# Softmax division of an attention stage moved from ScalarE to small DMAs and a VectorE reciprocal

## The chip, the cores and the metric

One Trainium2 chip, all 8 cores, each with one of eight independent sequences. The metric is device time in microseconds of the slowest core, the median of several runs.

## What is computed

For each core x is [4096, 1024]. The layer is `x + attention(xn) + ffn(xn)` with `xn = layernorm(x)`:

```python
allowed = (j % 4 == 0) | (abs(i - j) <= 8)            # 1024 strided keys, and a band
scores = where(allowed, q * sigmoid(us) @ k.T / sqrt(64), -inf)   # 16 heads of 64
out = softmax(scores) @ v @ o_w + o_b
r = sigmoid(xr @ W_r.T); k = square(relu(xk @ W_k.T)); ffn = r * (k @ W_v.T)
# xr, xk: mixes of xn with the row before
```

The part that changes is the softmax's division: the weighted values of a head are divided by the sum of its exponentials.

## The kernel before

The sequence is worked in 8 tiles of 512 queries (NT). A first stage (to about 650 us in the profile) makes, tile by tile, the normalized and transposed x, keys, values and the feed-forward part, and puts x transposed (`xnT_scr`), band keys (`ktc_scr`), band values (`v_scr`) and the sum without attention (`y_scr`) in DRAM.

The attention stage then goes over 64 head pairs, p = 8 t + pr. A pair has nine steps (KINDS): eight groups of 128 strided keys and one band. In a step TensorE makes the scores of both heads, two steps ahead (`scores`, lines 721 and 728, two 64-row matmuls side by side), ScalarE takes the exponential of both (lines 600 and 603, 1024 columns), and TensorE weighs the values of the step before (`weigh`, line 736; `weigh_band`, line 750, after VectorE has masked the band, line 514). The value matrices carry a block of ones, so that each head's sums of exponentials stand in the other 64 partitions of the same PSUM bank.

Between these, TensorE works off "fills" of eight matmuls: the query projection of the next tile (line 684) and the output projection of the tile before (line 697). `pair_fills` gives each pair up to two: one taken whole after the first scores of the pair ("before"), one spread over the steps, one matmul a step ("spread"). Tiles 1 to 6 have 16 fills, two a pair; tiles 0 and 7 have 8. In tile 7 pair 0 has none, pair 1 two, the others one.

When a pair's weighing ends, VectorE copies the two PSUM banks (`take_weighed`, lines 489 and 490). ScalarE, after the third step of the next pair, divides (`divide`): Ln of either head's sums (lines 585 and 586) and one Exp of the negative (line 590), which is the reciprocal. VectorE multiplies (`scale_heads`, lines 496 and 497) in that same pair, behind the band mask and the evacuation of the "before" fill. After the last pair, TensorE makes the last tile's output projection (`last_output`, line 794): 42 matmuls that need pairs up to 62, six that need pair 63, and 16 more. All waits are semaphores written by hand, and the order on each engine is that of its function.

SyncE's queue carries all bulk loads of this stage: the band of keys and values of the next tile (lines 258 and 263), y (line 295) and x transposed (line 298). GpSimd's queue carries the output stores (line 354).

Of the kernel before, what the change touches and what calls it, by code (L numbers as in the profile page):

```python
# [35 lines left out]
def build_nc():  # L36
# [26 lines left out]
    def sem(name):  # L63
        return es.enter_context(nc.semaphore(name))
# [35 lines left out]
    qT = [xk, wfr[:, 0:4096]]  # L100
    ava = wfr[:, 4096:5120].bitcast(F32)
    avb = wfr[:, 5120:6144].bitcast(F32)
    lnd = wfr[:, 6144:7168].bitcast(F32)
    rec = wfr[:, 7168:8192].bitcast(F32)
    attnT = [wfv[:, 0:4096], wfv[:, 4096:8192]]
# [9 lines left out]
    def bank(b):  # L115
        return ps[:, b * 512:(b + 1) * 512]
# [51 lines left out]
    def q_fill(t, m):  # L168
        return m if t == 0 else (8 if t == 1 else 16 * (t - 1)) + m
# [40 lines left out]
    def x_count(n):  # L210

        return 16 if n <= 3 else 16 * ((n - 4) // 3 + 2)

    def sync_program(sp):
# [39 lines left out]

        def load_band(t):
            lo = 384 * t - 6
            s0, s1 = max(lo, 0), min(lo + 416, CK)
            sp.dma_start(out=bandk[t % 2].rearrange("p (i w) -> p i w", i=8)[:, :, s0 - lo: s1 - lo],
                         in_=ktc_scr[:, :, s0:s1]).then_inc(bk_ld[t % 2], 16)
            for c in range(4):  # L260
                vlo = 384 * t + 96 * c - 6
                v0, v1 = max(vlo, 0), min(vlo + 108, CK)
                sp.dma_start(out=bandv[t % 2][v0 - vlo: v1 - vlo, c * 1536:(c + 1) * 1536],
                             in_=v_scr[v0:v1, :]).then_inc(bv_ld[t % 2], 16)

        sp.wait_ge(xn_done, 4 * NT)
# [9 lines left out]
        sp.wait_ge(edge_set, 2)  # L276
        load_band(0)
# [3 lines left out]
        sp.wait_ge(y_done, 8 * NT)  # L281
        sp.wait_ge(gate_done, 8 * NT)
        for i in range(2):
            sp.wait_ge(y_st[i], 16 * 2 * NT)
        for t in range(NT):
            if t + 1 < NT:
                if t >= 1:
                    sp.wait_ge(av_ps, 8 * t)
                load_band(t + 1)
            if t >= 1:  # L290
                for f in range(4):
                    if t >= 2:
                        sp.wait_ge(o_st[f], 16 * (t - 1))
                    r = 4 * (t - 1) + f
                    sp.dma_start(out=yio[f], in_=y_scr[r * 128:(r + 1) * 128, :]).then_inc(y2_ld[f], 16)
            if t + 2 < NT:
                sp.wait_ge(fill_ps, q_fill(t + 1, 7) + 1)
                sp.dma_start(out=xnq[:], in_=xnT_scr[t + 2]).then_inc(xq_ld, 16)
        for f in range(4):
            sp.wait_ge(o_st[f], 16 * (NT - 1))  # L300
            r = 4 * (NT - 1) + f
            sp.dma_start(out=yio[f], in_=y_scr[r * 128:(r + 1) * 128, :]).then_inc(y2_ld[f], 16)

    def gpsimd_program(gp):
# [21 lines left out]
        for t in range(NT):  # L326
            if t == NT - 1:
# [5 lines left out]
                for i in range(3):  # L333
# [15 lines left out]
                     in_=o_w.rearrange("(i p) m -> p i m", p=128)).then_inc(wo_ld, 16)  # L349
        for t in range(NT):  # L350
            for f in range(4):
                gp.wait_ge(fill_evac, o_fill(t, 2 * f + 1) + 1)
                r = 4 * t + f
                gp.dma_start(out=out[r * 128:(r + 1) * 128, :], in_=yio[f]).then_inc(o_st[f], 16)  # L354
        for f in range(4):
            gp.wait_ge(o_st[f], 16 * NT)

    def vector_program(v):
# [126 lines left out]
        def take_weighed(p):  # L485
            v.wait_ge(av_ps, p + 1)
            if p >= 1:
                v.wait_ge(attn_done, 2 * p)
            v.tensor_copy(ava, bank(4)).then_inc(av_evac, 1)  # L489
            v.tensor_copy(avb, bank(5)).then_inc(av_evac, 1)  # L490
# [12 lines left out]
        for t in range(NT):  # L503
            which = 1 if t == 0 else (2 if t == NT - 1 else 0)
            mask = masks[0:108, which * 1024:(which + 1) * 1024]
            for pr in range(8):
# [11 lines left out]
                if p >= 1:  # L518
                    scale_heads(p - 1)
        take_weighed(NPAIR - 1)  # L520
        scale_heads(NPAIR - 1)
        for j in range(8):
            take_fill(o_fill(NT - 1, j))

    def scalar_program(a):
# [56 lines left out]
        def divide(p):  # L582

            a.wait_ge(av_evac, 2 * (p + 1))
            a.activation(lnd[0:64, :], ava[64:128, :], AF.Ln).then_inc(ln_done, 1)
            a.activation(lnd[64:128, :], avb[0:64, :], AF.Ln).then_inc(ln_done, 1)
            a.wait_ge(ln_done, 2 * (p + 1))
            if p >= 1:
                a.wait_ge(attn_done, 2 * p)
            a.activation(rec, lnd, AF.Exp, scale=-1.0).then_inc(rec_done, 1)  # L590

        for n in range(NSTEP):
# [8 lines left out]
            else:  # L601
                g = 0 if k == 0 else k - 1
                a.activation(pbuf[g % 4], src, AF.Exp).then_inc(e_done, 1)  # L603
            if k == 2 and p >= 1:
                divide(p - 1)
        divide(NPAIR - 1)

    def tensor_program(pe):
# [66 lines left out]
        def fill(n):  # L675
# [29 lines left out]
        def scores(n):  # L705
# [171 lines left out]
```

## Time and profile before

| | us |
|---|---|
| median of 3 runs (lowest to highest) | 1389.93 (1389.77 to 1390.7) |
| profiled execution, span of the slowest core | 1388.9 |
| spans of the eight cores | 1385.2 to 1388.9 |
| TensorE busy / ScalarE busy / VectorE busy | 1301.8 / 878.9 / 646.3 |
| granted clock of TensorE, mean of the cores | 0.98 |
| attention stage, pairs 0 to 63 by line 489 | 670.4 to 1364.3 |

The span goes from the first to the last instruction of a core; the runs' times hold about 1 us more around it. A busy TensorE is not one at its peak, as its matmuls are pipelined. "L603" is line 603. PEld is TensorE's loading of weights, beside its matmuls. The last columns of a view by stretches are the granted clock, the mean busy share of the 16 DMA engines, and GB/s.

### The profile page before, as it was taken

What the parts mean: (1) busy time and instruction counts of PE and PEld (TensorE: products, weight loads), DVE (VectorE), ACT (ScalarE), POOL (GpSimd) and SP (SyncE); (2) the same over time, 40 slices, a digit from 0 to 9 for tenths busy, and PEclk for the clock granted to TensorE, in tenths of its full rate; (3) what the DMA queues carried; (4) which work ended last, traced back from release to release, by engine and by line L of the source; (5) the groups of instructions that cost most, each with busy time, mean ns of one, the idle gap of its engine ahead of it and who ended that gap; (6) DMA issues with size and microseconds to landing.
All of it is one profiled execution on the core that took longest, in us unless ns stands there. A gap on an engine that the chain in (4) does not pass through costs nothing.

```text
span 1388.9 us, 20682 instructions; the slowest of 8 cores (1385.2 to 1388.9 us)
## 1 busy us (share of the span) xinstructions
PE 1301.8 (94%) x6912; PEld 523.3 (38%) x6912; DVE 646.3 (47%) x965; ACT 878.9 (63%) x1168; POOL 127.5 (9%) x112
## 2 busy tenths in 40 slices
PE   3559999999999999996999999999999999999996
PEld 1224444444444444442333333333333333333332
DVE  7513838383838383442333444444343344443433
ACT  1222424242424242421899999999999999999993
POOL 3101111111112020121000000000000000000000
PEclk9889999999999999998999999999999999999998
DMA  9994434343525261763505014142141221502212
GB/s 219 185 153 134 136 119 151 112 158 90 180 87 182 67 203 67 159 180 110 115 1 155 31 46 139 47 127 73 47 139 46 76 95 62 153 1 92 76 46 91
DMA packets 58396, 151.09 MB, mean 109 GB/s; under 512 B 4420, under 2 KB 22852, under 8 KB 56248
## 3 DMA queue, kind: packets, MB, share of 16 engines
q1 hardware_dynamic: 40760, 101.53, 23.6%
q0 software_dynamic: 17536, 48.24, 13.4%
q8 instruction: 61, 1.00, 0.3%
q14 instruction: 39, 0.32, 0.1%
HBM read 106.76 MB, written 57.67 MB: 118 GB/s over the span
## 4 chain that ended last, share of the span: by engine, by line
PE 82%; ACT 7%; DMA 6%; issue 2%; another core or an unknown queue 1%; DVE 1%; POOL 1%; SPq 0%; ACTq 0%; DVEq 0%; POOLq 0%
PE ps L623 37%; PE ps L736 16%; PE ps L728 10%; PE ps L684 7%; PE ps L697 6%; ACT W L603 6%; DMA W<-v_w 3%; PE ps L750 1%; PE ps L721 1%; DMA B<-x 1%; PE ps L794 1%; PE ps L614 1%; DMA y_scr<-B 1%; ACT W L600 1%
## 5 line engine op out<-in xcount | busy, mean ns | idle before, releaser
L603 ACT ACTIVATE W<-ps 128x1024 bf16<-128x1024 f32 x512 | 501.9, 1024 | 15.5 <-PE ps L728 7.4
L623 PE MATMUL ps<-W,B 128*128 128x512 bf16 x1536 | 340.5, 383 | 30.4 <-DMA W<-wv_t 14.4
L736 PE MATMUL ps<-W,vs 128*128 128x512 bf16 x1024 | 310.1, 385 | 1.5 <-ACT W L603 1.5
L623 PEld LDWEIGHTS ps<-W,B 128*128 128x128 bf16 x1536 | 150.8, 99 | 214.7 <-issue 40.1
L623 PE MATMUL ps<-B,W 128*128 128x512 bf16 x1024 | 228.0, 381 | 2.1 <-DVE B L392 1.6
L489 DVE COPY W<-ps 128x512 f32<-128x512 f32 x64 | 44.3, 692 | 382.1 <-PE ps L736 382.1
L684 PE MATMUL ps<-B,W 128*128 128x512 bf16 x512 | 152.2, 390 | 9.4 <-DVE B L477 6.0
L623 PEld LDWEIGHTS ps<-B,W 128*128 128x128 bf16 x1024 | 99.9, 98 | 121.4 <-issue 5.4
L579 ACT ACTIVATE B<-ps 128x512 f32<-128x512 f32 x64 | 38.2, 597 | 155.9 <-PE ps L623 155.9
L697 PE MATMUL ps<-W 128*128 128x512 bf16 x448 | 135.1, 381 | 0.0
L736 PEld LDWEIGHTS ps<-W,vs 128*128 128x128 bf16 x1024 | 63.6, 98 | 114.5 <-issue 93.5
L728 PE MATMUL ps<-B,kts 64*128 64x512 bf16 x512 | 98.9, 387 | 7.4 <-ACT W L603 6.7
L728 PE MATMUL ps<-W,kts 64*128 64x512 bf16 x512 | 98.7, 385 | 5.3 <-ACT W L603 4.8
L466 DVE TENSOR_TENSOR B<-B,ps 128x512 f32<-128x512 f32 x64 | 44.0, 687 | 121.2 <-PE ps L623 105.3
L320 POOL TENSOR_TENSOR B<-B,obrep 128x1024 f32<-128x1024 f32 x32 | 79.0, 2477 | 229.9 <-DMA B<-x 229.8
L572 ACT ACTIVATE B<-ps 128x512 bf16<-128x512 f32 x64 | 38.2, 597 | 74.7 <-PE ps L623 73.6
L354 POOL DMA_DIRECT2D out<-B x32 | 17.1, 533 | 709.4 <-DVE B L483 709.4
L684 PEld LDWEIGHTS ps<-B,W 128*128 128x128 bf16 x512 | 48.2, 99 | 72.5 <-issue 27.6
L444 DVE SCALAR_TENSOR_TENSOR B<-B,mum 128x512 bf16<-128x512 bf16 x64 | 71.0, 1179 | 0.0
L600 ACT ACTIVATE W<-ps 108x1024 bf16<-108x1024 f32 x64 | 66.1, 1032 | 5.8 <-PE ps L721 0.4
L471 DVE TENSOR_TENSOR B<-B 128x512 f32<-128x512 f32 x64 | 44.3, 693 | 54.6 <-POOL B L320 45.2
L455 DVE TENSOR_TENSOR B<-B 128x512 bf16<-128x512 bf16 x64 | 30.9, 484 | 80.8 <-ACT B L572 80.4
(67 smaller groups left out, 993.8 us busy)
## 6 DMA issues: line engine op xcount, KB each, us to landing
B<-x SPq DMA_DIRECT2D x64, 512.0 KB, 6.5
y_scr<-B POOLq DMA_DIRECT2D x32, 512.0 KB, 3.3
B<-y_scr SPq DMA_DIRECT2D x32, 512.0 KB, 13.7
out<-B POOLq DMA_DIRECT2D x32, 512.0 KB, 3.3
B<-v_scr SPq DMA_DIRECT2D x30, 324.0 KB
v_scr<-B SPq DMA_DIRECT2D x24, 384.0 KB, 2.5
xnT_scr<-B SPq DMA_DIRECT2D x8, 1024.0 KB, 11.7
B<-xnT_scr SPq DMA_DIRECT2D x8, 1024.0 KB, 4.8
```

Of the source, the lines that this page charges most:

```text
L320: gp.tensor_tensor(x2[r % 2], x2[r % 2], obrep[:], ALU.add).then_inc(ob_added, 1)
L444: v.scalar_tensor_tensor(xr[:, c], diff[:, c], mum1[:, i:i + 1], xnT[:, c], ALU.mult, ALU.add).then_inc(xr_done, 1)
L466: v.tensor_mul(sig[n % 2], sig[n % 2], bank(group_bank(40 * t + 24 + 2 * (2 * f + half) + 1))).then_inc(gate_done, 1)
L471: v.tensor_tensor(xh, xh, sig[n % 2], ALU.add).then_inc(y_done, 1)
L489: v.tensor_copy(ava, bank(4)).then_inc(av_evac, 1)
L600: a.activation(bp[p % 2][0:108, :], src[0:108, :], AF.Exp).then_inc(e_done, 1)
L603: a.activation(pbuf[g % 4], src, AF.Exp).then_inc(e_done, 1)
L623: inst = pe.matmul(bank(group_bank(n)), weights(i), moving(i), start=(i == 0), stop=(i == 7))
L684: inst = pe.matmul(bank(6 + n % 2), wq[:, i * 1024 + j * 128: i * 1024 + (j + 1) * 128], xnq[:, i * 512:(i + 1) * 512], start=(i == 0), st ...
L697: inst = pe.matmul(bank(6 + n % 2), attnT[t % 2][:, i * 512 + f * 128: i * 512 + (f + 1) * 128], wo[:, i * 1024 + half * 512: i * 1024 + ( ...
L728: inst = pe.matmul(bank(b + h), kts[rows, pr * 1024 + g * 128: pr * 1024 + (g + 1) * 128], qT[t % 2][rows, pr * 512:(pr + 1) * 512], start ...
L736: inst = pe.matmul(bank(4 + h), vs[:, g * 1536 + pr * 192 + 64 * h: g * 1536 + pr * 192 + 64 * h + 128], pbuf[g % 4][:, h * 512:(h + 1) * ...
```

## The change

For pairs 0 to 62 SyncE gathers each head's 512 sums from one partition into [128, 4] (two DMAs), VectorE takes the reciprocal of the [128, 8] tile (`invert_sums`), SyncE stores it to DRAM (`inv_scr`) and loads it back spread over 64 partitions for each head (two DMAs). VectorE scales a pair one pair later than before. `ava`, `avb` and `rec` have two buffers each. Pair 63 is still divided on ScalarE. Bulk loads of the attention stage, but for the first band and the first two x tiles, go to GpSimd's queue; y of a tile is loaded behind the stores of the tile before. In tile 7 the fills stand at pairs 2 to 7, two at pairs 2 and 3. The matmuls are the same.

```diff
+    inv_scr = nc.dram_tensor("inv_scr", [NPAIR, 2, 512], F32, kind="Internal").ap()
...
-        return (None, None) if pr == 0 else (first, first + 1) if pr == 1 else (first + pr, None)
+        if pr < 2:
+            return None, None
+        return (first + 2 * pr - 4, first + 2 * pr - 3) if pr < 4 else (first + pr, None)
...
     def sync_program(sp):
...
+        for p in range(NPAIR - 1):
+            i = p % 2
+            if p >= 2:
+                sp.wait_ge(inverted, p - 1)
+            for h, av in enumerate((ava, avb)):
+                row = 64 if h == 0 else 0
+                sp.wait_ge(av_evac, 2 * p + h + 1)
+                sp.dma_start(out=sums[i][:, 4 * h:4 * h + 4],
+                             in_=av[i][row:row + 1, :].rearrange("o (p j) -> o p j", j=4)
+                             ).then_inc(sums_ld[i], 16)
+            sp.wait_ge(inverted, p + 1)
+            sp.dma_start(out=inv_scr[p].rearrange("h (p j) -> p h j", j=4),
+                         in_=inverse[i].rearrange("p (h j) -> p h j", h=2)).then_inc(inv_st[i], 16)
+            sp.wait_ge(inv_st[i], 16 * (p // 2 + 1))
+            if p >= 2:
+                sp.wait_ge(attn_done, 2 * (p - 1))
+            for h in range(2):
+                sp.dma_start(out=rec[i][64 * h:64 * h + 64, :],
+                             in_=inv_scr[p, h:h + 1, :].broadcast_to((64, 512))).then_inc(rec_ld[i], 16)
...
     def gpsimd_program(gp):
...
+        load_band(gp, 1)
+        def load_y(t):
+            for f in range(4):
+                if t >= 1:
+                    gp.wait_ge(o_st[f], 16 * t)
...
+        load_y(0)
+        gp.wait_ge(fill_ps, q_fill(1, 7) + 1)
+        gp.dma_start(out=xnq[:], in_=xnT_scr[2]).then_inc(xq2_ld, 16)
+        for t in range(1, NT):
+            if t + 1 < NT:
+                gp.wait_ge(av_ps, 8 * t)
+                load_band(gp, t + 1)
+            if t + 2 < NT:
+                gp.wait_ge(fill_ps, q_fill(t + 1, 7) + 1)
+                gp.dma_start(out=xnq[:], in_=xnT_scr[t + 2]).then_inc(xq2_ld, 16)
+            store_out(t - 1)
+            load_y(t)
+        store_out(NT - 1)
...
     def vector_program(v):
...
+        def invert_sums(p):
+            v.wait_ge(sums_ld[p % 2], 32 * (p // 2 + 1))
+            if p >= 2:
+                v.wait_ge(inv_st[p % 2], 16 * (p // 2))
+            v.reciprocal(inverse[p % 2], sums[p % 2]).then_inc(inverted, 1)
...
                 if p >= 1:
-                    scale_heads(p - 1)
+                    invert_sums(p - 1)
+                if p >= 2:
+                    scale_heads(p - 2)
         take_weighed(NPAIR - 1)
+        scale_heads(NPAIR - 2)
         scale_heads(NPAIR - 1)
...
     def scalar_program(a):
...
-            if k == 2 and p >= 1:
-                divide(p - 1)
         divide(NPAIR - 1)
```

Three places in the order of the instructions follow. On ScalarE, one pair of a middle tile before (`W` holds the exponentials and, in lines 585 to 590, the copied values and their reciprocal):

```order
L603 ACTIVATE W<-ps 128x1024 [waits s_ps]
L585 ACTIVATE W<-W 64x512 [waits av_evac]
L586 ACTIVATE W<-W 64x512
L590 ACTIVATE W<-W 128x512 [waits ln_done,attn_done]
L603 ACTIVATE W<-ps 128x1024 [waits s_ps] x7
L600 ACTIVATE W<-ps 108x1024 [waits s_ps,band_masked]
```

and now, to the end of the program:

```order
L657 ACTIVATE W<-ps 108x1024 [waits s_ps,band_masked]
L660 ACTIVATE W<-ps 128x1024 [waits s_ps] x8
L657 ACTIVATE W<-ps 108x1024 [waits s_ps,band_masked]
L660 ACTIVATE W<-ps 128x1024 [waits s_ps] x7
L644 ACTIVATE B<-W 64x512 [waits av_evac,attn_done]
L645 ACTIVATE B<-W 64x512
L647 ACTIVATE B<-B 128x512 [waits ln_done]
```

The three instructions of the division are gone from every pair but the last. On VectorE, the last pair and the tail before (`e_done` is the exponential, `y2_ld` the load of y):

```order
L489 COPY W<-ps 128x512 [waits av_ps,attn_done]
L490 COPY W<-ps 128x512
L514 TENSOR_TENSOR W<-W,B 108x1024 [waits e_done]
L483 TENSOR_TENSOR B<-ps,B 128x512 [waits fill_ps,y2_ld3]
L496 TENSOR_TENSOR W<-W 64x512 [waits rec_done]
L497 TENSOR_TENSOR W<-W 64x512
L489 COPY W<-ps 128x512 [waits av_ps,attn_done]
L490 COPY W<-ps 128x512
L496 TENSOR_TENSOR W<-W 64x512 [waits rec_done]
L497 TENSOR_TENSOR W<-W 64x512
```

and now:

```order
L532 COPY W<-ps 128x512 [waits av_ps,attn_done]
L533 COPY W<-ps 128x512
L568 TENSOR_TENSOR W<-W,B 108x1024 [waits e_done]
L526 TENSOR_TENSOR B<-ps,B 128x512 [waits fill_ps,y2_ld3]
L539 RECIPROCAL B<-B 128x8 [waits sums_ld0,inv_st0]
L548 TENSOR_TENSOR W<-W,B 64x512 [waits rec_ld1]
L550 TENSOR_TENSOR W<-W,B 64x512
L532 COPY W<-ps 128x512 [waits av_ps,attn_done]
L533 COPY W<-ps 128x512
L548 TENSOR_TENSOR W<-W,B 64x512 [waits rec_ld0]
L550 TENSOR_TENSOR W<-W,B 64x512
L548 TENSOR_TENSOR W<-W,B 64x512 [waits rec_done]
```

The scaling of pair 62 stood ahead of the copies of pair 63 and now stands behind them; each pair has a reciprocal that waits for a DMA, ahead of the scaling of the pair before it. On SyncE's queue, one middle tile before:

```order
L258 DMA B<-ktc_scr 128x8x416 [waits av_ps]
L263 DMA B<-v_scr 108x1536 x4
L295 DMA B<-y_scr 128x1024 [waits o_st0]
L295 DMA B<-y_scr 128x1024 [waits o_st1]
L295 DMA B<-y_scr 128x1024 [waits o_st2]
L295 DMA B<-y_scr 128x1024 [waits o_st3]
L298 DMA B<-xnT_scr 128x4096 [waits fill_ps]
```

and now, one pair:

```order
L307 DMA B<-W 128x1x4 [waits inverted,av_evac]
L307 DMA B<-W 128x1x4 [waits av_evac]
L311 DMA inv_scr<-B 128x2x4 [waits inverted]
L317 DMA B<-inv_scr 64x512 [waits inv_st0,attn_done]
L317 DMA B<-inv_scr 64x512
```

The loads have left this queue, and five small DMAs a pair stand on it, the third and fourth behind a wait each.

## Rows read from the trace of the kernel before

**Rows 1.** The page's part 4: the chain of waits that ended last, its shares by engine.
```profile
PE 82%; ACT 7%; DMA 6%; issue 2%; another core or an unknown queue 1%; DVE 1%; POOL 1%; SPq 0%; ACTq 0%; DVEq 0%; POOLq 0%
```

**Rows 2.** Copies of line 489, one a pair, in three stretches: duration, first and last start.
```profile
L489 DVE COPY W<-ps x8: 691/692/692, 670.4 to 742.6; 128x512 f32<-128x512 f32 x8
...
L489 DVE COPY W<-ps x49: 691/692/693, 742.6 to 1281.3; 128x512 f32<-128x512 f32 x49
...
L489 DVE COPY W<-ps x9: 691/692/692, 1281.3 to 1364.3; 128x512 f32<-128x512 f32 x9
```

**Rows 3.** Busy time by stretch: TensorE, weight loads, VectorE, ScalarE, GpSimd; clock; DMA.
```profile
742.60:1281.30 538.70, 538.65 (x3074) 190.00 (x3072) 221.04 (x336) 515.18 (x577) 12.26 (x23) 1.00 0.26 84
```

**Rows 4.** Scores, line 728, from 754 to 1270 us: what their idle time waited for.
```profile
  issue: 139.3, 367
```

**Rows 5.** Timeline of a middle pair, TensorE and one exponential: start, us, instruction, count.
```profile
906.37 0.39 PE L728 MATMUL ps<-B,kts 64*128 64x512 bf16 x2
...
906.87 1.02 ACT L603 ACTIVATE W<-ps 128x1024 bf16<-128x1024 f32 x1
...
909.29 0.38 PE L697 MATMUL ps<-W 128*128 128x512 bf16 x1
909.60 0.40 PE L721 MATMUL ps<-B 64*128 64x128 bf16 x8
...
912.75 0.59 PE L736 MATMUL ps<-W,vs 128*128 128x512 bf16 x2
...
913.60 0.39 PE L697 MATMUL ps<-W 128*128 128x512 bf16 x1
913.92 0.39 PE L728 MATMUL ps<-B,kts 64*128 64x512 bf16 x2
```

**Rows 6.** Timeline of a pair in tile 0, idle time before in brackets.
```profile
701.08 0.39 PE L728 MATMUL ps<-B,kts 64*128 64x512 bf16 x2
...
701.93 0.68 DVE L490 COPY W<-ps 128x512 f32<-128x512 f32 x1
...
703.67 0.61 PE L728 MATMUL ps<-B,kts 64*128 64x512 bf16 x4
...
704.74 6.49 ACT L603 ACTIVATE W<-ps 128x1024 bf16<-128x1024 f32 x7
...
705.89 0.39 PE L728 MATMUL ps<-B,kts 64*128 64x512 bf16 x2 [0.63 <-ACT W L603]
...
711.07 1.07 ACT L600 ACTIVATE W<-ps 108x1024 bf16<-108x1024 f32 x1
...
711.38 0.39 PE L728 MATMUL ps<-B,kts 64*128 64x512 bf16 x2
```

**Rows 7.** DMAs, us to landing: a small load; output stores; a burst with DMA share.
```profile
identt<-ident SPq DMA_DIRECT2D x1, 32.0 KB, 1.9
...
DMA to landing us min/median/max: 2.9/3.3/10.0
...
921.80:944.00 22.20, 22.20 (x128) 7.91 (x128) 9.29 (x14) 21.09 (x25) 0.53 (x1) 1.00 0.71 218
```

**Rows 8.** Timeline of a middle pair, VectorE: first copy and last evacuation.
```profile
899.49 0.69 DVE L489 COPY W<-ps 128x512 f32<-128x512 f32 x1 [6.15 <-PE ps L736]
...
902.02 0.68 DVE L483 TENSOR_TENSOR B<-ps,B 128x512 f32<-128x512 f32 x1
```

**Rows 9.** TensorE's wait for the x tile, and the stretch behind it with its clock.
```profile
PE ps L684 <- DMA B<-xnT_scr: 3.3, 1, 3.3
...
657.50:664.20 6.70, 5.90 (x16) 1.73 (x17) 0.75 (x1) 0.83 (x1) 0.00 (x0) 0.50 0.99 151
```

**Rows 10.** Timeline of the tail: last output matmuls, second copy, end of the last division.
```profile
1363.93 13.97 PE L794 MATMUL ps<-W 128*128 128x512 bf16 x64
...
1364.87 0.68 DVE L490 COPY W<-ps 128x512 f32<-128x512 f32 x1
...
1367.08 0.63 ACT L590 ACTIVATE W<-W 128x512 f32<-128x512 f32 x1
```

More of the change, by code:

```diff
@@ L100, in build_nc @@
     qT = [xk, wfr[:, 0:4096]]
[L101 to L104, printed above, removed]
+    ava = [wfr[:, 4096 + i * 2048: 5120 + i * 2048].bitcast(F32) for i in range(2)]
+    avb = [wfr[:, 5120 + i * 2048: 6144 + i * 2048].bitcast(F32) for i in range(2)]
+    rec = [B[:, 35072:36096].bitcast(F32), B[:, 39680:40704].bitcast(F32)]
+    sums = [B[:, 40704 + i * 16: 40720 + i * 16].bitcast(F32) for i in range(2)]
+    inverse = [B[:, 40736 + i * 16: 40752 + i * 16].bitcast(F32) for i in range(2)]
     attnT = [wfv[:, 0:4096], wfv[:, 4096:8192]]
@@ L145, in build_nc @@
                                                     sem("rec_done"), sem("attn_done"))
+    sums_ld = [sem(f"sums_ld{i}") for i in range(2)]
+    inverted, inv_st = sem("inverted"), [sem(f"inv_st{i}") for i in range(2)]
+    rec_ld = [sem(f"rec_ld{i}") for i in range(2)]
     y2_ld = [sem(f"y2_ld{i}") for i in range(4)]
@@ L212, in x_count, with xq_loaded, band_k_loaded, band_v_loaded @@
         return 16 if n <= 3 else 16 * ((n - 4) // 3 + 2)
+    def xq_loaded(t):
+        return (xq_ld, 16 * (t + 1)) if t < 2 else (xq2_ld, 16 * (t - 1))
+    def band_k_loaded(t):
+        return (bk0_ld, 16) if t == 0 else (bk_ld[t % 2], 16 * ((t + 1) // 2))
+    def band_v_loaded(t):
+        return (bv0_ld, 64) if t == 0 else (bv_ld[t % 2], 64 * ((t + 1) // 2))
+    def load_band(eng, t):
+        lo = 384 * t - 6
+        s0, s1 = max(lo, 0), min(lo + 416, CK)
+        eng.dma_start(out=bandk[t % 2].rearrange("p (i w) -> p i w", i=8)[:, :, s0 - lo: s1 - lo],
+                     in_=ktc_scr[:, :, s0:s1]).then_inc(band_k_loaded(t)[0], 16)
+        for c in range(4):
+            vlo = 384 * t + 96 * c - 6
+            v0, v1 = max(vlo, 0), min(vlo + 108, CK)
+            eng.dma_start(out=bandv[t % 2][v0 - vlo: v1 - vlo, c * 1536:(c + 1) * 1536],
+                         in_=v_scr[v0:v1, :]).then_inc(band_v_loaded(t)[0], 16)
     def sync_program(sp):
@@ L253, in sync_program @@
                 load_again(4 * t + 3)
[L255 to L264, printed above, removed]
         sp.wait_ge(xn_done, 4 * NT)
@@ L276, in sync_program @@
         sp.wait_ge(edge_set, 2)
-        load_band(0)
+        load_band(sp, 0)
         load_again(4 * NT - 1)
@@ L280, in sync_program @@
         sp.dma_start(out=xnq[:], in_=xnT_scr[1]).then_inc(xq_ld, 16)
[L281 to L302, printed above, removed]
+        for p in range(NPAIR - 1):
[17 more added lines that the diff above has]
+                             in_=inv_scr[p, h:h + 1, :].broadcast_to((64, 512))).then_inc(rec_ld[i], 16)
     def gpsimd_program(gp):
@@ L349, in gpsimd_program, with store_out @@
                      in_=o_w.rearrange("(i p) m -> p i m", p=128)).then_inc(wo_ld, 16)
-        for t in range(NT):
+        gp.wait_ge(y_done, 8 * NT)
+        gp.wait_ge(gate_done, 8 * NT)
+        for i in range(2):
+            gp.wait_ge(y_st[i], 16 * 2 * NT)
+        load_band(gp, 1)
[3 more added lines that the diff above has]
+                    gp.wait_ge(o_st[f], 16 * t)
+                r = 4 * t + f
+                gp.dma_start(out=yio[f], in_=y_scr[r * 128:(r + 1) * 128, :]).then_inc(y2_ld[f], 16)
+        def store_out(t):
             for f in range(4):
@@ L486, in take_weighed @@
             v.wait_ge(av_ps, p + 1)
[L487 to L490, printed above, removed]
+            if p >= 2:
+                v.wait_ge(attn_done, 2 * (p - 1))
+            v.tensor_copy(ava[p % 2], bank(4)).then_inc(av_evac, 1)
+            v.tensor_copy(avb[p % 2], bank(5)).then_inc(av_evac, 1)
+        def invert_sums(p):
[3 more added lines that the diff above has]
+            v.reciprocal(inverse[p % 2], sums[p % 2]).then_inc(inverted, 1)
         def scale_heads(p):
@@ L494, in scale_heads @@
             c = slice(pr * 512, (pr + 1) * 512)
-            v.wait_ge(rec_done, p + 1)
-            v.tensor_mul(attnT[t % 2][0:64, c], ava[0:64, :], rec[0:64, :]).then_inc(attn_done, 1)
-            v.tensor_mul(attnT[t % 2][64:128, c], avb[64:128, :], rec[64:128, :]).then_inc(attn_done, 1)
+            if by_scratch(p):
+                v.wait_ge(rec_ld[p % 2], 32 * (p // 2 + 1))
+            else:
+                v.wait_ge(rec_done, p - NPAIR + 2)
+            v.tensor_mul(attnT[t % 2][0:64, c], ava[p % 2][0:64, :],
+                         rec[p % 2][0:64, :]).then_inc(attn_done, 1)
+            v.tensor_mul(attnT[t % 2][64:128, c], avb[p % 2][64:128, :],
+                         rec[p % 2][64:128, :]).then_inc(attn_done, 1)
         v.wait_ge(us_step, 4)
@@ L582, in divide @@
         def divide(p):
+            r = rec[p % 2]
             a.wait_ge(av_evac, 2 * (p + 1))
[L585 to L590, printed above, removed]
+            a.wait_ge(attn_done, 2 * (p - 1))
+            a.activation(r[0:64, :], ava[p % 2][64:128, :], AF.Ln).then_inc(ln_done, 1)
+            a.activation(r[64:128, :], avb[p % 2][0:64, :], AF.Ln).then_inc(ln_done, 1)
+            a.wait_ge(ln_done, 2 * (p - NPAIR + 2))
+            a.activation(r, r, AF.Exp, scale=-1.0).then_inc(rec_done, 1)
         for n in range(NSTEP):
```

11 lines of the change are left out of this document (7 added, 4 removed).

## The prediction, made before the change was timed

> **What bounds the kernel now.** I read the chain of waits first, then the attention stage (from 670 us) in three stretches, because the share of busy time mixes them. The chain that ended last runs 82% on TensorE [rows 1]. In attention the unit is the head pair, and one VectorE copy of line 489 stands at the start of each, so first and last copy with their count give the time of a pair [rows 2]: 7 pairs in 72.2 us (10.31 each) in tile 0, 48 in 538.7 us (11.22 each) in the middle, 8 in 83.0 us in tile 7.
>
> In the middle stretch TensorE is busy 538.65 of 538.70 us and ScalarE 515.18, or 96% [rows 3]. Either could be the bound, so the waits decide: of 367 gaps ahead of a score weight load from 754 to 1270 us all are "issue", and none waits for ScalarE [rows 4]. One step is scores, two weighing matmuls and one fill matmul: three of them from 906.37 to 909.60, 1.08 us each. The spacing from a 128-row matmul to the 64-row scores is 0.31 (909.29 to 909.60), and it is the same, 0.32, at 913.60 to 913.92, where the exponential it needs ended long before [rows 5]. So here **TensorE is the bound and ScalarE barely keeps up beside it**.
>
> In tile 0 there is no spread fill, and **ScalarE is the bound**: seven exponentials start 0.90 us apart (704.74 to 711.07), the two Ln and the Exp of the division end there only then, and scores then wait 0.63 us for ScalarE at 705.89 [rows 6]. Tile 7 is alike but for its one pair with a spread fill.
>
> **The change part by part.** Durations are from one execution, span 1388.9 us; the median of the runs is 1389.93, 1.0 more, and I add differences to the median. About 2.8 us (0.2%) is what a measurement can tell from no change.
>
> *Ln, Ln, Exp off ScalarE for 63 of 64 pairs.* In tiles 1 to 6 the work beside it is TensorE's own 11.22 us: worth **0**. If ScalarE were the bound there after all, up to 1.9 us times 48 pairs, some 90 us, would go. The Trainium skill, page TensorEngine Tiling (Array Packing), section Key Properties, says that changing the tiling mode drains TensorE; by that rule the 0.31 us at each switch are TensorE's own and the sum stays, by the reading of ScalarE's 96% it would be 1300 us. The trace sides with the rule: 0.32 us without any wait for ScalarE.
>
> In tile 0 I follow one loop [rows 6]: scores start at 701.08, and eight fill matmuls and a weighing stand ahead of those at 703.67 (the row holds two steps). The exponential behind the division needs the first step's, which end about 704.06; with 0.11 to ScalarE (scores of 906.37 end at 906.76, their exponential starts at 906.87 [rows 5]) the exponential can start at 704.17 and not at 704.74. So the division lies mostly in a hole that TensorE's eight fill matmuls make anyway, and its 1.9 us (three instructions of 0.63 [rows 10]) are worth only **0.57 us a pair**. Check: 3.09 us to that start, six intervals of 0.904, 1.07 for the last exponential and 0.14 to the scores give 9.73 for 10.30. Seven pairs: **-4.0 us**.
>
> *Tile 7's fills moved.* Pairs 0 and 1 lose their fills; weighing then waits only for the two copies, which end at 702.61 in the same place of the loop, so scores come 0.44 us earlier than with fills and a pair takes 9.73 - 0.44 = 9.3. Pairs 2 and 3 carry two fills and take the middle's 11.22. Four with one fill take 9.73, the last 0.4 less as now. Sum 18.6 + 22.4 + 38.9 - 0.4 = 79.5 for 83.0: **-3.5 us**.
>
> *SyncE's chain for each pair.* Two DMAs gather the sums, VectorE inverts them, one DMA stores them, two spread them. The trace has no such DMA; the nearest row is a 32 KB load at 1.9 us, then a store of 512 KB at 2.9, and the same store at 10.0 when loads are under way [rows 7]. I take 2.0 each in quiet (nearest in bytes to the first), 10 as the upper end. VectorE's copies end at +1.3, the sums land at +3.4, which is when VectorE is through its other work (902.02 + 0.68 is +3.2 behind the copy at 899.49) [rows 8]. The store lands at +5.7, the spread at +8. SyncE is free 3 us ahead of the next pair and the scaling, in the pair after, needs it only at +14.7: **0 in quiet**. The cover is VectorE's idle time, 318 us of 538.7 in the middle [rows 3], 6 us a pair; behind a late reciprocal are queued two multiplies and then the next copies, for which TensorE's first weighing waits.
>
> *A VectorE reciprocal of 128x8 a pair.* Between nothing and the 0.68 us of any of its rows here; hidden by the same idle time: 0.
>
> *Bulk loads on GpSimd's queue.* In each middle tile the band, y and x loads fill 22 of 90 us (at a DMA share of 0.71) [rows 7], and they are wanted tens of us later: 0 by themselves. GpSimd's computing ended before. What they do to the small DMAs is a rival below. At 655 to 658 us TensorE waits 3.3 us for x [rows 9], the same load on the same queue, with less behind it there: between 0 and -1, I take 0.
>
> *The tail.* Now the last output matmuls begin at 1363.93, straight behind the last weighing, as pair 62 was scaled before; in the change its scaling stands behind the copies that end at 1365.55, and takes 2 x 0.69, so TensorE starts at about 1367.0: **+3.1 us**. The last division (ScalarE, until 1367.8) stays hidden by 42 matmuls [rows 10]. The spread of pair 62 meets the last y loads, all four issued when the last stores are: it is wanted 10.7 us after that pair's copies start and lands at +8 in quiet, at up to +12: 0 to +1.5. And TensorE stands idle 3.1 to 4.6 us: its wait of 3.3 us before [rows 9] was followed by 6.7 us at a granted clock of 0.50 (1.2 GHz instead of 2.4), costing half of it, 3.3. So 0 to +4.8 more; I take **+1.5**, a third, since the quiet landing is in time and an idle time of that length is at the edge.
>
> Sum: -4.0 - 3.5 + 3.1 + 1.5 = **-2.9**, 1387.0 us.
>
> **The rivals.**
> *A, the forecast:* two stretches gain, the tail gives half back: 1384.5 to 1388.5. Chance 0.57; of that 0.35 is faster by over 0.2%, 0.20 within, 0.02 slower.
>
> *B, late sums: slower.* If each small DMA takes the 10 us of the store under load, then from the start of a burst: the first pair's store lands at +13.4, SyncE issues its spread until +14.3, only then gathers the second pair's sums, which land at +24; the reciprocal and two multiplies put the copies due at +22.4 to +25.5. With the 0.7 us that TensorE's first weighing has to spare (copies from 910.72 end at 912.0, it starts at 912.75 [rows 2, 5]) this is some 2.4 us at each of 7 bursts, +17: 1404 us. It decides above about 8.5 us a DMA; at 6 or 7 us, sums land at +20 and nothing waits. For it: the 10.0 us row. Against it: that store moves 512 KB, these move 4 KB and 256 KB. Chance 0.15. The Trainium skill, page DMA: Bandwidth & Descriptors, section Issuing engines are not separate DMA queues, says that DMAs of all issuing engines run on the same 16 DMA engines and interleave; by that rule a queue of their own does not shield the small DMAs, and the trace agrees in that stores on GpSimd's queue take 10.0 us beside loads on SyncE's.
>
> *C, the half clock in the tail:* the full +3.3 and a late spread: 1389 to 1391. For: the one wait of 3.3 us. Against: that one had another wait just ahead. Chance 0.17 (0.13 within, 0.04 slower).
>
> *D, the tail is free,* or tile 0's loop shrinks to ScalarE's 9 x 0.904 = 8.1 us: 1382 and below. Against it: the eight fill matmuls stay. Chance 0.07.
>
> *E, ScalarE bounds the middle,* 1300 us. Against it: no wait. Chance 0.04.
>
> **How the numbers follow.** Likeliest is A, 1387.0, at the edge of what can be measured. Faster 0.35 + 0.07 + 0.04 = 0.46; same 0.20 + 0.13 = 0.33; slower 0.02 + 0.04 + 0.15 = 0.21. The range 1382.5 to 1394 holds A, C, the most of D and B's case of few late bursts, and leaves out E and most of B. A's own range is 1384.5 to 1388.5.
>
> **What would show it.** Right: copies 9.7 us apart in tile 0, 11.22 in the middle, about 79.5 us for tile 7's eight pairs; the last output matmuls some 3 us behind the last weighing; ScalarE's busy share in the middle down to 80% with nothing won there. Wrong: middle pairs under 11.2 (E), or the pair after each burst over 12 us with VectorE waiting on a DMA ahead of the reciprocal (B); a granted clock under 1 behind the last weighing (C).

## The result, and the profile after

The changed kernel is **slower: 1434.07 us** (1425.66 to 1441.99) against 1389.85 for the kernel before in the same session, a ratio of 1.0316 [1.0276, 1.0355]. Forecast were 1387.0 and a range up to 1394. Rival B came about, at more than twice its price: the middle stretch lost 39.5 us where B had 17.

| profiled execution | before | after |
|---|---|---|
| span of the slowest core, us | 1388.9 | 1433.1 |
| start to the first of the 64 copies | 670.4 | 670.1 |
| **loop**: first copy to last | 693.9 | 729.6 |
| **tail**: last copy to the end | 24.6 | 33.5 |
| DMA packets, of them under 512 B | 58396, 4420 | 96908, 41894 |

Loop and tail are the two figures by which every kernel below is read. On the eight cores the loop is 693.8 to 694.1 before and 710 to 730 after, the tail 24.6 to 24.7 and 33 to 37.

The chain that ended last (part 4 of the page), by engine; [rows 1] had DMA at 6%. Below it, pieces of the same chain in order of time (start, us, what).

```profile
PE 72%; DMA 16%; ACT 4%; issue 3%; DVE 2%; another core or an unknown queue 1%; SPq 1%; POOL 1%; DVEq 0%; ACTq 0%; POOLq 0%
...
836.64 8.90 DMA inv_scr<-B
847.55 12.03 DMA B<-W
937.17 9.32 DMA inv_scr<-B
948.97 10.56 DMA B<-W
```

Two of the new small DMAs, a store of 4 KB and a gather of 2 KB, stand in the chain for 8.9 and 12.0 us at one tile border, and for 9.3 and 10.6 at the next. The copies that open each pair, line 532 now (as [rows 2]), by stretch:

```profile
L532 DVE COPY W<-ps x8: 672/692/692, 670.1 to 741.5; 128x512 f32<-128x512 f32 x8
...
L532 DVE COPY W<-ps x49: 691/692/693, 741.5 to 1319.7; 128x512 f32<-128x512 f32 x49
...
L532 DVE COPY W<-ps x9: 691/692/693, 1319.7 to 1399.6; 128x512 f32<-128x512 f32 x9
...
L532 DVE COPY W<-ps x8: 691/692/693, 765.8 to 844.0; 128x512 f32<-128x512 f32 x8
...
L532 DVE COPY W<-ps x2: 692/692/693, 861.3 to 874.6; 128x512 f32<-128x512 f32 x2
```

Tile 7 is near its forecast (79.9 for 79.5), tile 0 is not (71.4 for 68.2), and the middle takes 578.2 for 538.7. In tile 0 the first two pairs take 11.7 and 11.1 us, beside band and y loads that GpSimd issued before them and that land until 686.8. Between tile borders a pair is still 11.2 us (seven in 78.2). At the border two pairs are long: 844.0 to 861.3 is 17.3 and 861.3 to 874.6 is 13.3.

The first of them on VectorE (start, us, instruction, idle time before it), and SyncE's issues there:

```profile
844.66 0.68 DVE L533 COPY W<-ps 128x512 f32<-128x512 f32 x1
...
846.71 0.75 DVE L520 TENSOR_SCALAR W<-ps,tiny 128x512 bf16<-128x512 f32 x1
859.74 0.20 DVE L539 RECIPROCAL B<-B 128x8 f32<-128x8 f32 x1 [12.28 <-DMA B<-W]
859.86 0.67 DVE L548 TENSOR_TENSOR W<-W,B 64x512 bf16<-64x512 f32 x1
860.55 0.69 DVE L550 TENSOR_TENSOR W<-W,B 64x512 bf16<-64x512 f32 x1
861.35 0.69 DVE L532 COPY W<-ps 128x512 f32<-128x512 f32 x1
```

```profile
836.64 0.37 SPq L311 DMA_DIRECT2D inv_scr<-B  x1
845.67 1.12 SPq L317 DMA_DIRECT2D B<-inv_scr  x2
846.95 1.31 SPq L307 DMA_DIRECT2D B<-W  x2
```

GpSimd issues y loads from 836.34 on. The store of pair 15's inverses goes out at 836.64 and SyncE waits for it until 845.5, so pair 16's sums, copied by 845.3, are gathered only at 846.95. They land at 859.6. The copies due at 855.27 (844.05 + 11.22) stand behind the reciprocal on VectorE and run at 861.35, 6.1 us late. TensorE's weighing waits for them and stands idle for 5.4 us. Its granted clock then falls to 0.50 (1.2 GHz), which makes the second long pair (columns as [rows 3]):

```profile
861.80:868.60 6.80, 5.35 (x20) 1.87 (x22) 4.32 (x8) 2.24 (x3) 0.00 (x0) 0.50 0.22 40
```

The gathers (line 307) and the store (line 311) between borders, from 780 to 830 us, then both and the spreads (line 317) at this one, us to landing:

```profile
L307 SPq DMA_DIRECT2D B<-W x8: 495/516/933, 788.7 to 823.0; - x8
...
DMA to landing us min/median/max: 2.0/2.0/5.1
...
L311 SPq DMA_DIRECT2D inv_scr<-B x5: 365/366/366, 780.6 to 825.4; - x5
...
DMA to landing us min/median/max: 1.5/3.1/4.2
...
L307 SPq DMA_DIRECT2D B<-W x2: 502/604/705, 846.9 to 847.6; - x2
...
DMA to landing us min/median/max: 11.0/11.5/12.0
...
L311 SPq DMA_DIRECT2D inv_scr<-B x1: 366/366/366, 836.6 to 836.6; - x1
...
DMA to landing us min/median/max: 8.9/8.9/8.9
...
L317 SPq DMA_DIRECT2D B<-inv_scr x2: 471/537/603, 845.7 to 846.2; - x2
...
DMA to landing us min/median/max: 8.4/9.7/10.9
```

The spreads take 2.9 us between borders. The gathers at this border did not have their queue to themselves: the two spreads were issued ahead of them on it and landed at 854.1 and 857.1, and the gathers followed at 857.9 and 859.6. How much of the 12.0 us is the gather's own was not separated. That a gather can be late with nothing ahead of it shows at the first pair: issued at 670.8 and 671.4 beside bulk loads, its gathers took 9.0 and 10.1 us.

And the tail, for [rows 10]: TensorE's last weighing and last output matmuls; pair 62's scaling on VectorE.

```profile
1398.87 0.59 PE L791 MATMUL ps<-W,vs 128*128 128x512 bf16 x2 [0.33 <-ACT W L660]
1407.87 15.67 PE L849 MATMUL ps<-W 128*128 128x512 bf16 x63 [8.41 <-DVE W L550]
...
1406.21 0.68 DVE L548 TENSOR_TENSOR W<-W,B 64x512 bf16<-64x512 f32 x1 [5.29 <-DMA B<-inv_scr]
```

### The profile page after: what moved, and what is told of

The parts are those of the page before. It is cut to its first block, busy times and chain, and to the rows that moved or that the text cites. A ratio compares the mean times of both kernels' runs of the same rounds, so it can differ in the third digit from the quotient of the medians.

```text
span 1433.1 us, 21045 instructions; the slowest of 8 cores (1410.4 to 1433.1 us)
## 1 busy us (share of the span) xinstructions
PE 1300.0 (91%) x6777; PEld 525.8 (37%) x6912; DVE 649.0 (45%) x1028; ACT 774.5 (54%) x979; POOL 168.8 (12%) x185
## 2 busy tenths in 40 slices
DMA packets 96908, 168.17 MB, mean 117 GB/s; under 512 B 41894, under 2 KB 53158, under 8 KB 94756
## 4 chain that ended last, share of the span: by engine, by line
PE 72%; DMA 16%; ACT 4%; issue 3%; DVE 2%; another core or an unknown queue 1%; SPq 1%; POOL 1%; DVEq 0%; ACTq 0%; POOLq 0%
PE ps L678 36%; PE ps L791 13%; PE ps L783 8%; DMA B<-W 6%; PE ps L752 6%; PE ps L739 4%; ACT W L660 4%; DMA inv_scr<-B 3%; DMA W<-v_w 3%; PE ps L805 2%; DMA B<-x 1%; PE ps L849 1%; PE ps L776 1%; PE ps L669 1%
## 5 line engine op out<-in xcount | busy, mean ns | idle before, releaser
L660 ACT ACTIVATE W<-ps 128x1024 bf16<-128x1024 f32 x512 | 510.8, 1028 | 167.5 <-PE ps L783 156.9
L678 PE MATMUL ps<-B,W 128*128 128x512 bf16 x995 | 228.6, 384 | 5.7 <-DMA W<-k_w 4.3
L739 PE MATMUL ps<-B,W 128*128 128x512 bf16 x488 | 145.2, 392 | 9.8 <-DVE B L520 5.6
L752 PE MATMUL ps<-W 128*128 128x512 bf16 x423 | 127.6, 380 | 1.0 <-issue 1.0
L336 POOL TENSOR_TENSOR B<-B,obrep 128x1024 f32<-128x1024 f32 x32 | 78.2, 2448 | 228.4 <-DMA B<-x 228.4
L539 DVE RECIPROCAL B<-B 128x8 f32<-128x8 f32 x63 | 12.8, 203 | 156.8 <-DMA B<-W 156.8
L487 DVE SCALAR_TENSOR_TENSOR B<-B,mum 128x512 bf16<-128x512 bf16 x64 | 67.5, 1123 | 0.0
## 6 DMA issues: line engine op xcount, KB each, us to landing
B<-v_scr POOLq DMA_DIRECT2D x27, 324.0 KB, 13.4
```

The lines of the kernel that those rows point to most:

```text
L336: gp.tensor_tensor(x2[r % 2], x2[r % 2], obrep[:], ALU.add).then_inc(ob_added, 1)
L487: v.scalar_tensor_tensor(xr[:, c], diff[:, c], mum1[:, i:i + 1], xnT[:, c], ALU.mult, ALU.add).then_inc(xr_done, 1)
L678: inst = pe.matmul(bank(group_bank(n)), weights(i), moving(i), start=(i == 0), stop=(i == 7))
L739: inst = pe.matmul(bank(6 + n % 2), wq[:, i * 1024 + j * 128: i * 1024 + (j + 1) * 128], xnq[:, i * 512:(i + 1) * 512], start=(i == 0), st ...
L752: inst = pe.matmul(bank(6 + n % 2), attnT[t % 2][:, i * 512 + f * 128: i * 512 + (f + 1) * 128], wo[:, i * 1024 + half * 512: i * 1024 + ( ...
```

## The experiments

The theories: **T1**, the small DMAs share the 16 DMA engines with the bulk loads, packet by packet, and come late; **T2**, the bulk loads harm because of the queue that issues them; **T3**, the chain, or the reciprocal's place in VectorE's order, is too slow by itself. Ratios are to the kernel before on the same chip (its median was 1397.1 beside the one-row, swapped, sixteen-row and fills-only runs, 1389.7 to 1392.0 beside the others); loops and tails are over the eight cores of the profiled run.

**Bulk loads cut to one row** (and pacing, below) take the load away.

```
-    gp.dma_start(out=yio[f], in_=y_scr[r * 128:(r + 1) * 128, :])
+    w = 128 if t == 0 else 1
+    gp.dma_start(out=yio[f][0:w, :], in_=y_scr[r * 128:r * 128 + w, :])
...
```

> The band loads from tile 2 on, the y loads from tile 1 on and the x loads from tile 2 on bring one row each in place of 128 (so the output is not the reference's); every wait, every small DMA and the 512 KB stores stay. Theory T1 (the small DMAs of the division take turns, packet by packet, with the bulk loads on the 16 DMA engines, and come 8 to 12 us late): with the loads gone the sums land within 4 us at every tile border, the middle's pairs are all 11.2 us, the stalls of 43 us at the bursts and most of the half clock go: 1383 to 1391 us. Theory T3 (the chain of five small DMAs, or the reciprocal's place ahead of the copies on VectorE, is too slow by itself): nothing changes, 1425 to 1440. Theory T2 (GpSimd's queue) expects what T1 expects.

Measured 1.0049 [1.0030, 1.0068]; loop 688.8 to 693.0, tail 33.2 to 35.3. The middle (line 536 is its copy) is back to 538.5 us; below it the start of the last output matmuls:

```profile
L536 DVE COPY W<-ps x49: 691/692/693, 747.3 to 1285.8; 128x512 f32<-128x512 f32 x49
```

```profile
1369.04 15.66 PE L853 MATMUL ps<-W 128*128 128x512 bf16 x64 [3.44 <-DVE W L554]
```

T3 is out, but the time missed the range (1.0049 is 1397 us on a base of 1389.85). The tail's loss stayed, and so did that of tile 0, whose band and y loads were not cut (70.4 to 74.5 us for 68.2). On the profiled core the tail's loss is 3.4 us of idle time, 1.7 of half clock (15.66 for 13.97) and 3.3 of a longer closing DRAIN on GpSimd (9.0 for 5.8). The idle time fell from 8.4 us to 3.4: that is what pair 62's place behind the copies costs, and the rest of the 8.4 was the late spread. A rival to the sharing of DMA engines is that the bulk loads slow the DRAM. No run separates the two for the store and the spreads; the gathers do not touch DRAM, and those of the first pair were late with nothing ahead of them on their queue (9.0 and 10.1 us).

**The queues swapped**: the bulk program, output stores included, moved to SyncE and the chain of small DMAs to GpSimd, unchanged.

> The bulk loads and output stores of attention are issued by SyncE, the five small DMAs a pair by GpSimd. T1: the queue does not matter, since all share the same engines: the store of the inverses and the sums still take 8 to 12 us in a burst, the pairs at a tile border still take 13 to 19 us: 1425 to 1445 us. T2 (bulk loads harm because GpSimd issues them): the stalls go, pairs at tile borders 11.2 us, 1385 to 1395.

Measured 1.0276 [1.0254, 1.0298], 1435.11 us; loop 715 to 734, tail 27 to 32. VectorE's wait at the reciprocal is no shorter:

```profile
DVE B L539 <- DMA B<-W: 212.6, 62, 14.0
```

T2 is out: which engine issues does not matter for the loop. The tail is shorter than the change's 33 to 37, as the last stores are SyncE's here (see the closing part below).

**Sums on sixteen partitions**: the same bytes in pieces of 128 B and not of 16 B, and so in an eighth of SyncE's packets.

```
-    sums = [B[:, 40704 + i * 16: 40720 + i * 16].bitcast(F32) for i in range(2)]
+    sums = [B[0:16, 40704 + i * 128: 40832 + i * 128].bitcast(F32) for i in range(2)]
-    ... "o (p j) -> o p j", j=4
+    ... "o (p j) -> o p j", j=32
```

> The sums are gathered to 16 partitions of 32 values a head in place of 128 of 4, so a gather has 16 packets of 128 B for 128 of 16 B, and the store of the inverses 32 for 256; bytes, DMAs and waits are the same, the spreads unchanged. T1 (the delay under load goes by packets, one small behind each bulk one): in a burst the store takes about 3 us for 8.9, the gathers 3 to 5 for 11 to 12, the spreads stay at 8 to 11; the reciprocal no longer holds VectorE's copies, pairs at tile borders are back to about 11.2 us; the tail's late spread stays: 1388 to 1398 us. If the delay goes by DMAs or bytes and not by packets, or by T3: 1425 to 1440.

Measured 1.0044 [1.0025, 1.0063]; loop 688.5 to 693.8, tail 32 to 34. In the burst from 824 us of core 1 the store took 3.6 us, the spreads 7.1 and 8.4, and the gathers 6.3 and 6.9 where 3 to 5 was expected. From the store's issue to the second pair's sums it took 15.7 us (824.54 to 840.21), in the changed kernel 22.9 (836.64 to 859.58), and no pair at this border was longer than 11.2. What the two queues moved in 25 us around that burst, the changed kernel (835 to 860) first, then this one (823 to 848): packets, MB, share of the 16 engines:

```profile
q0 software_dynamic: 1264, 4.80, 73.5%
q1 hardware_dynamic: 930, 0.27, 6.1%
```

```profile
q0 software_dynamic: 1264, 4.80, 60.6%
q1 hardware_dynamic: 576, 0.54, 10.5%
```

Against the same 1264 bulk packets fewer small ones carried more bytes sooner. The store's delay does not go with its bytes, which are 4 KB both times. That it goes with its packets, as T1 has it, is not shown, and the swapped run speaks against it. There the profile has the store, two spreads and two gathers of a border (938.4 to 960 us of core 4) in 192 packets, where the changed kernel (836.6 to 860) has 720; the store is in 16 for 256. Yet the store took 7.3 us and the gathers 9.1 and 11.4. What these two kernels share, and the sixteen-row one does not, are pieces of 16 B. Large pieces are not safe either: a spread has 64 of 2 KB and took 8.4 to 10.9 us at the border above. What T1 keeps is that the small DMAs come late because bulk loads are under way; by which unit the engines share stays open. Nor are sixteen rows a full cure: at one border (922 us of core 1) the store still took 6.5 us and the gathers up to 9.1, and a pair 13.5.

**Loads paced**: the nine loads of a tile two at a time over pairs 0 to 4. The y of a tile is thus loaded in the tile after it, so tile 0 has no y load; all else is as in the change.

```
+    for k in range(5):
+        gp.wait_ge(av_ps, 8 * t + k)
...
```

> The changed kernel with the nine bulk loads of a tile (four y, five of the band) issued over pairs 0 to 4, two at a time, in place of all at the tile's border; the gathers keep their 16-byte packets. T1: each stretch of bulk traffic is some 4 us and not 20, so at most one of the chain's steps meets it, the sums are up to 5 us late and the reciprocal's wait is covered or nearly: loop 689 to 698, tail 33, ratio 1.003 to 1.010. Rival (any bulk load under way is enough to hold VectorE): stalls go from one long to several short ones, loop 710 to 730, ratio 1.02 to 1.03.

Measured 1.0073 [1.0052, 1.0093]; loop 686.9 to 688.2, tail 32 to 36. The copies (line 550) of core 2, and its wait at the reciprocal:

```profile
L550 DVE COPY W<-ps x8: 691/691/692, 662.0 to 730.4; 128x512 f32<-128x512 f32 x8
...
L550 DVE COPY W<-ps x49: 691/692/693, 730.4 to 1268.9; 128x512 f32<-128x512 f32 x49
...
L550 DVE COPY W<-ps x9: 691/692/692, 1268.9 to 1348.9; 128x512 f32<-128x512 f32 x9
```

```profile
DVE B L557 <- DMA B<-W: 166.5, 62, 6.7
```

Tile 0 takes 68.4, the middle 538.5, tile 7 80.0: nearly the forecast's loop (68.2, 538.7, 79.5). VectorE waits no less in sum than in the change (156.8 there), but never over 6.7 us at a time on this core, where 14.1 was the longest in the change; 6.6 us is what it has of idle time in a middle pair.

**The tail**: pair 62 divided on ScalarE inside pair 63, in the changed kernel and in the sixteen-row one.

```
     def by_scratch(p):
-        return p < NPAIR - 1
+        return p < NPAIR - 2
...
+            if n == 9 * (NPAIR - 1) + 2:
+                divide(NPAIR - 2)
```

> The changed kernel with pair 62 divided on ScalarE inside pair 63 and nothing else: the five small DMAs of 16-byte packets stay for 62 pairs. If the tail's 8.9 us are pair 62's own, copy 63 to the end falls to 24.6 to 26 us and the time by some 8.5: 1425 us, ratio 1.025; the loop keeps its 710 to 730 us.

Measured 1.0237 [1.0200, 1.0273], from two runs; tail 23.2, loop 701 to 725.

> The sixteen-row kernel, with pair 62 also divided on ScalarE inside pair 63's steps as in the kernel before, so its scaling stands ahead of the last copies again. If the tail's loss (copy 63 to the end 32 to 34 us for 24.6) comes from pair 62's scaling behind the copies and its late spread, it falls back to 24.6 to 26, the loop stays at 688.5 to 694 (693.9 before): about 8 us off 1.0044, so a ratio of 0.996 to 1.000 to the kernel before. If the tail's loss has another cause (the half clock alone, the closing of GpSimd's queue): 1.003 to 1.005 again.

Measured 0.9988 [0.9979, 0.9997], 1388.19 us; tail 23.2, loop 687.7 to 693.8. The tail's loss is pair 62's scaling and its late spread; 23.2 is below 24.6 because GpSimd's closing DRAIN is 1.5 us shorter.

**Parts of the change alone.** Tile 7's fills moved in the kernel before:

> The kernel before with tile 7's fills moved as in the change (none in pairs 0 and 1, two in pairs 2 and 3) and nothing else; the division stays on ScalarE. The forecast's step said -3.5 us with the division gone, and the middle's 11.22 for pairs 2 and 3 holds here too: pairs 0 and 1 about 9.9 (ScalarE's nine exponentials and the division), the rest 10.3: 83.0 falls to 82 to 83.5, so 0 to -1 us: 1389 to 1390. The rival that the move by itself is a loss expects 1392 or more; the rival that it is a gain of its own expects 1386.5.

Measured 1.0010 [1.0000, 1.0019]; loop 694.8 to 694.9, 1.0 us longer where 0 to -1 was expected: pairs 0 and 1 took 10.3 and not 9.9. And the bulk loads alone on GpSimd's queue:

> The kernel before with one part of the change alone: the band, y and x loads of attention issued by GpSimd, in the change's order; the division stays on ScalarE, tile 7's fills as before. The forecast's term for it was 0: loop 693.9, a ratio of 0.999 to 1.001 (GpSimd's closing DRAIN may be 1.5 us shorter, as in the kernels with this queue). A rival that the queue itself costs (loads later, waits at tile borders): 1.003 or more.

Measured 0.9998 [0.9987, 1.0010]; loop 693.8 to 694.0, tail 23.1 to 23.3.

**The mends together**, with and without the sixteen-row layout:

> All three mends together: the bulk loads paced over pairs 0 to 4, the sums on sixteen partitions, pair 62 divided on ScalarE. If the causes found are all there is, the loop is 687 to 688.5 (the paced run's 686.9, 693.9 before) and the tail 23.2 to 24.6: 8 us below the kernel before, ratio 0.993 to 0.996. If something else of the change still costs: 0.998 or more.

Measured **0.9950** [0.9936, 0.9963], 1383.80 us; loop 687.4 on every core, tail 23.4. That is within about 1 us of the forecast's loop (68.2 + 538.7 + 79.5 = 686.4).

> The changed kernel with the paced loads and pair 62 on ScalarE, the gathers with their 16-byte packets: does the layout of the gathers still matter once bursts are short? T1: a packet's turn costs little beside one or two loads, so as with sixteen rows, 0.993 to 0.997. If 16-byte packets cost beside any load: 0.998 to 1.003.

Measured 0.9967 [0.9955, 0.9979]. Six cores have a loop of 687.4 to 688.5, two of 691 and 693, so a few stalls are left; the intervals overlap, and whether the layout still matters in the time is open.

**No small DMA at all.** The sums stand on 64 partitions already, so VectorE can invert them in place.

```
+            v.reciprocal(rec[0:64, :], ava[64:128, :]).then_inc(rec_done, 1)
+            v.reciprocal(rec[64:128, :], avb[0:64, :]).then_inc(rec_done, 1)
```

> The kernel before with ScalarE's Ln, Ln and Exp replaced by two VectorE reciprocals of 64 x 512 a pair, straight from the copied sums (they stand on all 64 partitions already), without any small DMA; everything else as before. It measures what the small DMAs were to save. VectorE is idle 6.6 us of a middle pair's 11.22. If a reciprocal goes at the pace of a multiply (0.68 us), it hides: tile 0 wins 4 us, ratio 0.997. If one takes over 3.3 us, VectorE becomes the bound in the middle: with 4.2 us each a pair takes 4.6 + 8.4 = 13 us, 1480 us, ratio 1.06 or more.

Measured 1.0232 [1.0213, 1.0251]. A reciprocal takes 3.35 us, just over the limit, and not 4.2, so middle pairs are 11.6 and not 13. Of the 30.7 us that the loop loses, 19.8 are in the middle, 5.3 in tile 0 and 5.6 in tile 7.

```profile
L496 DVE RECIPROCAL W<-W 64x512 f32<-64x512 f32 x64 | 214.3, 3348 | 2.1
```

It costs by columns (0.20 us for the change's 8, 3.35 for 512), so one over 128 partitions should do for both heads:

```
+            v.tensor_copy(lnd[0:64, :], ava[64:128, :]).then_inc(ln_done, 1)
+            v.tensor_copy(lnd[64:128, :], avb[0:64, :]).then_inc(ln_done, 1)
+            v.reciprocal(rec, lnd).then_inc(rec_done, 1)
```

> The kernel before with the division off ScalarE but no small DMA: two copies of 64 x 512 bring both heads' sums to one tile, one VectorE reciprocal of 128 x 512 (3.35 us, if it costs by columns as the 64 x 512 ones did) and the two multiplies follow in the same pair, behind the mask and ahead of the fill's evacuation; tile 7's fills and all queues as before. VectorE's work is then 8.9 us of tile 0's 9.75 and 10.3 of the middle's 11.22. If that still fits in order: tile 0 9.75, middle 11.22, tile 7 78.6 (one pair without fill 9.4, one with two 11.1, six 9.75, the last 0.4 less), tail 24.6: 8 us below, ratio 0.993 to 0.996. If VectorE's block of 6 us makes a mask, a fill's bank or the copies late: pairs over 10 us in tile 0 or 11.3 in the middle, ratio 0.998 to 1.02.

Measured **0.9938** [0.9925, 0.9950], 1381.46 us; loop 685.7 on every core, tail 24.6. Its VectorE in a middle pair, and the copies in tile 0 and tile 7:

```profile
895.56 0.68 DVE L490 COPY W<-ps 128x512 f32<-128x512 f32 x1
...
898.04 0.42 DVE L495 COPY W<-W 64x512 f32<-64x512 f32 x1
898.57 3.35 DVE L497 RECIPROCAL W<-W 128x512 f32<-128x512 f32 x1
...
903.08 0.69 DVE L504 TENSOR_TENSOR W<-W 64x512 bf16<-64x512 f32 x1
906.17 0.69 DVE L489 COPY W<-ps 128x512 f32<-128x512 f32 x1 [2.40 <-PE ps L733]
```

```profile
L489 DVE COPY W<-ps x8: 690/691/692, 669.6 to 738.0; 128x512 f32<-128x512 f32 x8
...
L489 DVE COPY W<-ps x9: 690/691/692, 1276.5 to 1355.3; 128x512 f32<-128x512 f32 x9
```

VectorE is idle for 2.4 us ahead of the copies, and TensorE has no wait for VectorE in the whole stage. Tile 7 takes 78.8, less than with the fills moved (80.0). The Trainium skill, page VectorE: DVE Perf Modes, section First, the fixed hardware budget, says that Reciprocal is an iterative division with a repeat count of 8. The trace shows that it is dear, 3.35 us for 512 columns where the copies and the multiply above take 0.42 to 0.69; no run here shows the count.

**The closing part.** What was open in the tail, with the last four output stores on SyncE:

```
+        for f in range(4):
+            sp.wait_ge(fill_evac, o_fill(NT - 1, 2 * f + 1) + 1)
+            r = 4 * (NT - 1) + f
+            sp.dma_start(out=out[r * 128:(r + 1) * 128, :], in_=yio[f]).then_inc(o_last, 16)
```

> The one-reciprocal kernel with the last tile's four output stores issued by SyncE in place of GpSimd. Open in the tail: behind the last store GpSimd stands in a closing DRAIN of 5.8 us in the kernel before, 4.3 in the change and 9.0 where loads were cut to a row, while with the queues swapped the program ended 0.3 us behind the last landing. If that DRAIN is the price of GpSimd's having issued DMAs and can run beside other work, the tail falls from 24.6 to some 19 us and the ratio from 0.9938 to 0.989 to 0.991. If it waits for the program's end whichever engine stores last: 0.993 to 0.995 again.

Measured **0.9883** [0.9866, 0.9900], 1377.31 us; loop 685.7, tail 17.5 to 18.0. GpSimd's DRAIN now lies beside other work. It is the fastest of all here.

## Why the prediction was wrong

**The step that failed is the price of SyncE's chain beside the bulk loads.** "I take 2.0 each in quiet, 10 as the upper end" had both ends near: in quiet the gathers took 2.0 us, the spreads 2.9 and the store 1.5 to 4.2, and at the border above all five took 8.4 to 12.0. But the sum took the quiet end and put the chain at 0, where the middle lost 39.5 us. Rival B, which took the other end, got 0.15, because "that store moves 512 KB, these move 4 KB and 256 KB". Bytes were the wrong measure: the store of 4 KB took 8.9 us, nearly as long as the 10.0 of 512 KB [rows 7]. It goes in 256 pieces of 16 B, a gather of 2 KB in 128, and with pieces of 128 B the same store took 3.6. The Trainium skill, page DMA: Bandwidth & Descriptors, section Queues, rings and completion order, says that each DMA engine goes round the queues that have work, packet by packet, and that a packet is typically 9 to 17 descriptors. The trace agrees in that both queues move at once (720 packets of the small DMAs beside 1264 of the bulk ones from 836.6 to 860 us); the unit of the turns can't be read from it, as the swapped run was late with 192.

**B had the mechanism, and its times were near.** It counts from the first pair's copies, which start at 832.83 here (844.05 less 11.22); the burst begins 3.5 us later. It had the store landed at +13.4, the spreads issued by +14.3, the second pair's sums at +24 and the copies at +25.5; they came at +12.7, +14.0, +26.8 and +28.5. What it had too low is the last gather, 12.0 us for 10 and issued 0.6 us behind the other. So the copies, due at +22.4, are 6.1 us late where B had 3.1, and TensorE stands 5.4 us where B had 2.4. The half clock, which the forecast weighed in the tail alone, adds some 2 in the next pair (13.3 for 11.2): 8 us at this border. The x49 row has 39.5 us of it.

**The tail: +4.6 forecast, +8.9 measured.** The 3.1 us for pair 62's place are there (3.4 in the one-row run). The spread was to land by +12 from its pair's copies; the scaling that waits for it ran at +15.9 (1406.21 less 1390.3), since it met the last y loads, and TensorE stood 8.4 us. Half clock added 1.7 (15.67 for 13.97), and the shorter closing DRAIN took off 1.5: 8.6.

**Tile 7: right in size, wrong in its reason.** "Tile 7's fills moved: -3.5" was the gain of the division. The division off ScalarE gives -4.2 (83.0 to 78.8), the move alone loses 1.0, so the near hit of 79.9 for 79.5 is in part luck. The move belongs to the later scaling: read from the code, without it TensorE's fill of pair 57 would wait for pair 55's scaling, which stands behind that fill's evacuation on VectorE. That wasn't tried.

**What held.** TensorE bounds the middle: 538.5 to 538.7 us whether the division is on ScalarE, on VectorE or in DMAs, as long as nothing is late. Tile 0 at 9.77 us a pair (68.4 in seven) for 9.73, though only with the loads paced or with no small DMA. The bulk loads' queue is worth 0 by itself; the small reciprocal 0.20 us and hidden.

## What to carry to other kernels

A DMA in a loop's chain is to be priced at its landing beside the heaviest traffic that it can meet, and behind what stands ahead of it on its own queue. Few bytes are no reason for a low price: here 4 KB in pieces of 16 B took 8.9 us, and in pieces of 128 B 3.6. The stall that it causes is to be priced with the clock's fall behind it. An engine that waits in order holds all that is queued behind the wait, so a late small result is paid by whoever needs the next thing of that engine. Before a result is sent through DRAM to be spread, look whether the idle engine could do the whole work in place: here 3.35 us of VectorE, in 6.6 us of idle time, did away with five DMAs a pair.

## What was not expected of the hardware

Two DMAs of 2 KB needed 11.0 and 12.0 us beside bulk loads on another queue and behind two spreads on their own, 2.0 without loads. On GpSimd's queue the profile has the five small DMAs of a border in 192 packets, on SyncE's in 720, and they were late on either. A program whose GpSimd issues the last stores ended 6.1 us behind their landing, of which its closing DRAIN is 5.8 in the kernel before (4.3 in the change, 4.6 with its loads paced, 9.0 where they were cut to a row); with the last stores on SyncE the end came 0.3 us behind the landing. Why the DRAIN has these lengths stays open.
